# A two-layer convolution kernel: four plane loads moved ahead of a loop's branch, two statistics chunks moved ahead of a phase

## The chip, the core and the metric

The kernel runs on one core of a Trainium2 chip. The metric is device time in microseconds for one execution of the whole program; lower is better. All times of rows are microseconds from the start of the profiled span unless a row says ns.

## What is computed

The input x is 16 images of 64 channels, 224 by 224, in float32. Two residual layers follow each other. Each takes a group norm with 32 groups of two channels, a convolution of what it gives, and adds its own input.

```python
# layer 0: masked 3x3 convolution
x = x + conv3x3(gn(x), weight * masks) + bias
# layer 1: 16 of 64 channels through 1x31, then 31x1 depthwise filters, then 1x1 over all, gelu
v = gn(x)
x1 = dw_31x1(dw_1x31(v[:, :16]))
x = x + gelu(einsum('bchw,oc->bohw', concat(x1, v[:, 16:]), w1) + b1)
```

The statistics of a group norm run over a whole image, so each layer of an image can start only when the one before it is complete.

## The kernel before, in words

**Layout.** An image lies with channel in 64 partitions, and its upper and lower halves of 112 rows in the two halves of the 128 partitions. It is worked in 28 chunks of four rows in each half (CH = 28). The result of the first layer, x1, stays in SBUF as a whole image; its first 16 channels (the planes) are also saved to DRAM, since the long filters need another layout, with image rows in the partitions.

**Phases and turns.** All engines run the same outline: phase, turn, phase, turn, and so on; in the code a turn is called `between`. In `phase(n)` two images are worked at once, chunk by chunk: image n gets the end of its second layer (the 1x1 mix on TensorE, L618 to L629; the gelu on ScalarE, L451 to L461; the addition on VectorE; the store), and image m = n + 1 gets its first layer (normalization on ScalarE, the 3x3 convolution on TensorE, its evacuation and statistics on VectorE). Beside that, the statistics of the first layer of image n + 2 are taken from chunks that are loaded for this alone (`load_stats`, L212). In `between(n)` the 16 planes of image n are filtered: SP loads a plane from DRAM (`load_plane`), ScalarE normalizes it (L503), TensorE does the vertical filter as matmuls with a band matrix (L700, L702), ScalarE copies the result out of PSUM (L509), TensorE does the horizontal filter, VectorE adds a bias (L945), and ScalarE's queue stores the rows in DRAM (L513). SP then loads them back into the image's layout (`load_d`, L241). Twelve of the next statistics chunks (0 to 11) are taken during the turn, in between the planes.

**Order on each engine.** The order of instructions is written out by hand. On VectorE the statistics chunks 0 to 3 stand ahead of the first plane's bias, and chunk c + 4 behind plane c's. On SP, `load_stats` of chunk k waits until VectorE is done with chunk k - 4's buffer or a later one (L213). On ScalarE, `load_stats` for the other half of the partitions stands between plane steps. `store` and `load_x` are split between SP and ScalarE by halves too.

**Loops.** The bodies of phase and turn are unrolled, and one hardware loop runs over images. SP uses `images` (L157), whose loop body is turn, then phase: its way back comes behind a phase's last step, right ahead of the turn's first DMA. The other four engines use `images_turned` (L167), whose loop body is phase, then turn: their way back comes behind a turn, right ahead of the phase's first step. SP's loop runs 14 times, the others' 13 times.

**Lines that the steps touch.** On SP, the last step of a phase issues the last two saves of x1 (`save`, L238), a store (L229), a load of the next image's chunk (L224) and the edge row (`load_edge`, L259). Then comes the branch (L159). The turn begins with waits for all saves of the image and for the last statistics (L350, L352), the first four planes (L355), and the statistics chunks 0 to 3 (L218). At the turn's end SP waits until the filtered rows are in DRAM (L376) and issues six DMAs for the first three chunks of them (L244). The phase starts with `restore` (L253), which waits for the mix of its chunk, `load_d`, and statistics chunks SB and SB + 1 (SB = 12) in halves of 224 KB. On ScalarE the phase starts with the gelu of chunk 0 (L457, L459), the other halves of chunks 12 and 13 (L218), then normalization of chunk 3 and the gelu of chunk 1. On TensorE it starts with three mixes (L627), each waiting for its filtered rows and for the gelu before it, and then goes on with the convolution (L599).

Of the kernel before, what the change touches and what calls it, by code (L numbers as in the profile page):

```python
# [16 lines left out]
def conv_preact_kernel(nc, x, w_co, w_ci, bias0, cmask, imask, k_v, k_h, b_h, b_v, w1t, b1,  # L17
# [26 lines left out]
    DR = 7  # L44
# [8 lines left out]
    with ExitStack() as ctx:  # L53
# [177 lines left out]
        @block.sync  # L231
        def _(sp):
            def save(m, c, k):

                sp.wait_ge(evac_done, m * CH + c + k + EV0)
                for h in range(2):
                    r = HH * h + BL * c
                    sp.dma_start(s_dram[:, r:r + BL * k, :], x1[C * h:C * h + SPLIT, BL * c:BL * (c + k), :]  # L238
                                 ).then_inc(saved, 16)

            def load_d(j):  # L241
                for h in range(2):
                    r = HH * h + BL * j
                    sp.dma_start(x1[C * h:C * h + SPLIT, BL * j:BL * j + BL, :], d_dram[:, r:r + BL, :]  # L244
                                 ).then_inc(d_in[j % DR], 16)

            def restore(n, j):
                sp.wait_ge(mix_done, n * CH + j + 1)
                if j >= 4:
                    sp.wait_ge(sum_done, n * CH + j - 2)  # L250
                for h in range(2):
                    r = HH * h + BL * j
                    sp.dma_start(x1[C * h:C * h + SPLIT, BL * j:BL * j + BL, :], s_dram[:, r:r + BL, :]  # L253
                                 ).then_inc(r_in[j % 4], 16)

            def load_edge(m, h):
                sp.wait_ge(edge_z32[h], m)
                r = HH - h
                sp.dma_start(xe[halves[h], :], x[m][:, r, :]).then_inc(edge_in[h], 16)  # L259

            def load_first(t, u):
                k = 4 * t + u
                if not (isinstance(t, int) and t == 0):
                    sp.wait_ge(stat_used, k)
                for h, half in enumerate(halves):
                    sp.dma_start(first[u][half], x[0][:, bass.ds(HH * h + k * BL, BL), :]
                                 ).then_inc(first_in[u], 16)

            for u in range(4):
                load_first(0, u)  # L270

            for half in halves:
                masks = [m.bitcast(U8).rearrange("a c -> c a") for m in (cmask, imask)]
                for dst, src in ((wco_sb[half], w_co), (wci_sb[half], w_ci), (v[half, B0:B0 + 1], bias0),
                                 (v[half, B1:B1 + 1], b1), (m8[half, 0:1], masks[0]),
                                 (m8[half, 1:2], masks[1])):
                    sp.dma_start(dst, src).then_inc(params_in, 16)
            sp.dma_start(idn, ident).then_inc(params_in, 16)
            sp.dma_start(gavg[:], group_avg).then_inc(params_in, 16)
            sp.dma_start(pick_sb[:], pick).then_inc(params_in, 16)  # L280
            sp.dma_start(sel[:], x1_sel).then_inc(params_in, 16)
            sp.dma_start(bhv[:, 0, :], b_h).then_inc(params_in, 16)
            sp.dma_start(bhv[:, 1, :], b_v).then_inc(params_in, 16)
            sp.wait_ge(prep, 1)
            off = HH - 1
            sp.dma_start(taps[0:SPLIT, off:off + K], k_v).then_inc(taps_in, 16)
            sp.dma_start(taps[SPLIT:2 * SPLIT, off:off + K], k_h).then_inc(taps_in, 16)
            for half in halves:
                sp.dma_start(w1s[half, :], w1t).then_inc(taps_in, 16)

            with sp.Fori(1, CH // 4) as t:
                for u in range(4):
                    load_first(t, u)
            load_edge(0, 1)
            for c in range(6):
                load_x(sp, 0, c, both)
            load_edge(0, 0)
            for k in range(SA0 + 2):
                load_stats(sp, 1, k, both)

            def skew_out():
                sp.wait_ge(taps_in, 64)
                sp.dma_start(skew.ap()[:, :, 0:2 * P],
                             taps.rearrange("f (a k) -> f a k", a=1).broadcast_to([2 * SPLIT, HH, 2 * P])
                             ).then_inc(taps_out, 16)

            def toe_back():
                sp.wait_ge(taps_out, 16)
                sp.dma_start(toe[:], bass.AP(skew, off, [[2 * P, HH], [HH * (2 * P + 1), 2 * SPLIT], [1, TW]])
                             ).then_inc(toe_in, 16)  # L310

            def phase(n, mix, conv, stats):
                m = n + 1
                ahead = SB if mix else SA0
                if mix:
                    for j in range(2):
                        restore(n, j)
                        load_d(j + 3)
                        if stats:
                            load_stats(sp, m + 1, ahead + j, (0,))  # L320
                for j in range(CH):
                    if mix and j + 2 < CH:
                        restore(n, j + 2)
                    if conv and j == CH - 1:
                        save(m, j - 1, 1)
                        save(m, j, 1)
                    if mix:
                        store(sp, n, j, 0)
                        if j + 5 < CH:
                            load_d(j + 5)  # L330
                    if conv:
                        if j + 6 < CH:
                            load_x(sp, m, j + 6, (0,))
                        elif stats:
                            if j + 6 == CH:
                                load_edge(m + 1, 1)
                            load_x(sp, m + 1, j + 6 - CH, (0,))
                            if j == CH - 1:
                                load_edge(m + 1, 0)
                    if stats and j + ahead + 2 < CH:  # L340
                        load_stats(sp, m + 1, j + ahead + 2, (0,))
                    if conv and j and j % 2 == 0:
                        save(m, j - 2, 2)
                    if not mix and j == 1:
                        skew_out()
                    if not mix and j == 3:
                        toe_back()

            def between(n, conv, stats):
                sp.wait_ge(saved, (n + 1) * 16 * (CH + 2))  # L350
                if conv:
                    sp.wait_ge(stat_used, (n + 2) * CH + 3)  # L352

                def load_plane(c):
                    sp.dma_start(zt[:, c % 4], s_dram[c:c + 1].rearrange("a (m p) w -> p (a m) w", m=2)  # L355
                                 ).then_inc(zt_in[c % 4], 16)

                for c in range(4):
                    load_plane(c)
                if stats:  # L360
                    for k in range(2):
                        load_stats(sp, n + 2, k, (0,))
                    for u in (0, 1):
                        sp.wait_ge(o_out[u], 1 + 32 * OU * n)
                    for k in range(2, 4):
                        load_stats(sp, n + 2, k, (0,))
                for c in range(SPLIT - 4):
                    sp.wait_ge(va_done, n * SPLIT + c + 1)
                    load_plane(c + 4)
                    if stats and c + 4 < PB:  # L370
                        load_stats(sp, n + 2, c + 4, (0,))
                if stats:
                    for k in range(PB, SB):
                        load_stats(sp, n + 2, k, (0,))
                for u in range(4):
                    sp.wait_ge(d_out[u], 1 + (n + 1) * 16 * QS)  # L376
                for j in range(3):
                    load_d(j)

            images(sp, phase, between)  # L380
            for u in range(4):
                sp.wait_ge(o_out[u], 1 + 32 * OU * NI)
# [36 lines left out]
        def _(act):  # L419
# [28 lines left out]
            def phase(n, mix, conv, stats):  # L448
# [13 lines left out]

                if mix:
                    gelu(0)
                    if stats:
                        for k in range(SB, SB + 2):
                            load_stats(act, m + 1, k, (1,))
                for j in range(CH):
                    if conv:
                        if j + 3 < CH:  # L470
# [19 lines left out]
            def between(n, conv, stats):  # L490
# [36 lines left out]
                        store_plane(c - 3)  # L527
                for c in range(SPLIT - 3, SPLIT):
                    store_plane(c)

            images_turned(act, phase, between)

# [471 lines left out]
```

## Time and profile before

| what | before |
|---|---|
| runs | 3925.54 us median of 3 (3923.28 to 3942.63) |
| profiled execution | 3925.92 us, span 3924.1 us |
| mean granted TensorE clock | 0.936 |
| busy: TensorE matmul, VectorE, ScalarE, GpSimd | 85%, 74%, 55%, 22% |
| DMA | 892.69 MB, 227 GB/s mean |

The span is what the profile covers; the execution's own time is 1.8 us longer. Busy shares are means over phases and turns, which have different limits, so they say little about one place. In a row of the chain or the timeline the first number is the start, the second the duration, and "SPq L355" is the queue of SP at line 355; "issue" is time in which an engine waited for nothing that the profile shows.

### The profile page before, as it was taken

To read this page: it belongs to the slowest core of one execution; us is meant where nothing else is said; L and a number is where in the kernel's file an instruction comes from. 1 tells how busy PE (TensorE), PEld (TensorE's weight loads), DVE (VectorE), ACT (ScalarE), POOL (GpSimd) and SP (SyncE) were. 2 spreads that over 40 slices of the span, in tenths; PEclk is the share of its full clock that TensorE was granted. 3 is DMA by queue.
4 is the path that set the end of the run, shared out by engine and by line. 5 is a ranking of instruction groups with operands and counts; after the bars stand their busy time and mean duration, and the time that the engine had idled before them with its cause. 6 is when DMAs were issued, how large, how long until landed. Compare 5 with 4: busy or idle time off the path is not lost.

```text
span 3924.1 us, 151494 instructions
## 1 busy us (share of the span) xinstructions
PE 3352.8 (85%) x60162; PEld 2481.2 (63%) x60162; DVE 2892.1 (74%) x4489; ACT 2168.3 (55%) x2834; POOL 871.1 (22%) x484
## 2 busy tenths in 40 slices
PE   1898979889798897979889798897979889798985
PEld 1566656657576576757667676566757666666770
DVE  5666858678596876959779596876959778585863
ACT  1335646556464655646556464655646556465655
POOL 0221313223131221312223131221312223131310
PEclk9998989989899898989989899998989989899995
DMA  9958889887888879889788898879889887886767
GB/s 216 226 129 233 240 214 262 214 243 229 221 257 223 244 222 238 247 213 266 216 242 227 228 259 220 250 220 233 247 216 266 217 244 225 230 253 181 215 175 200
DMA packets 422873, 892.69 MB, mean 227 GB/s; under 512 B 89412, under 2 KB 213444, under 8 KB 422084
## 3 DMA queue, kind: packets, MB, share of 16 engines
q1 hardware_dynamic: 256644, 532.41, 51.2%
q10 hardware_dynamic: 165440, 349.67, 31.4%
q8 instruction: 506, 8.29, 0.9%
q14 instruction: 283, 2.32, 0.2%
HBM read 569.77 MB, written 311.95 MB: 225 GB/s over the span
## 4 chain that ended last, share of the span: by engine, by line
PE 43%; DMA 19%; SPq 17%; issue 10%; DVE 8%; ACTq 2%; ACT 2%; DVEq 0%; POOL 0%; POOLq 0%
PE ps L599 31%; DMA x<-s_x_split 7%; PE ps L627 6%; DMA gt<-in_x 4%; SPq L253 4%; SPq L244 4%; PE ps L700 3%; PE ps L702 3%; DMA s_dw_out<-work 3%; SPq L238 3%; DVE x L866 2%; DMA planes<-s_x_split 2%; SPq L229 2%; DVE st L737 2%; SPq L224 2%
## 5 line engine op out<-in xcount | busy, mean ns | idle before, releaser
L599 PE MATMUL ps<-zh,wt 64*64 64x448 f16 (+1 forms) x34560 | 1845.5, 340 | 61.6 <-DVE x L866 42.3
L599 PEld LDWEIGHTS ps<-zh,wt 64*64 64x64 f16 x34560 | 1222.0, 108 | 586.6 <-issue 282.1
L395 POOL TENSOR_TENSOR zl<-z,zh 128x896 f16<-128x896 f32 x448 | 854.0, 1906 | 2740.0 <-ACT z L429 2733.4
L599 PE MATMUL ps<-zl,wt 64*64 64x448 f16 (+1 forms) x17280 | 1082.6, 338 | 7.2 <-issue 7.2
L599 PEld LDWEIGHTS ps<-zl,wt 64*64 64x64 f16 x17280 | 647.0, 107 | 179.2 <-issue 13.1
L426 ACT ACTIVATE zh<-xt,v 128x896 f16<-128x896 f32 x448 | 509.4, 1137 | 388.7 <-PE ps L599 173.5
L627 PE MATMUL ps<-x,w1n 64*64 64x448 f32 x3584 | 486.6, 608 | 243.8 <-DMA x<-s_dw_out 150.4
L866 DVE SCALAR_TENSOR_TENSOR x<-ps,v,xt 64x448 f32<-64x448 f32 x896 | 612.2, 683 | 13.4
L855 DVE SCALAR_TENSOR_TENSOR gt<-gt,v,x 128x896 f32<-128x896 f32 x224 | 340.6, 1521 | 265.1 <-DMA x<-s_x_split 264.5
L874 DVE BATCH_NORM_STATS2 st<-x 128x6 f32<-128x448 f32 x896 | 516.5, 618 | 15.5
L429 ACT ACTIVATE z<-xt,v 128x896 f32<-128x896 f32 x448 | 501.9, 1120 | 0.0
L855 DVE SCALAR_TENSOR_TENSOR work<-work,v,x 128x896 f32<-128x896 f32 x224 | 347.2, 1550 | 101.7 <-DMA x<-s_x_split 89.6
L503 ACT ACTIVATE planes<-planes,bc 112x448 f32<-112x448 f32 x256 | 192.7, 758 | 394.2 <-DMA planes<-s_x_split 358.5
L737 DVE BATCH_NORM_STATS2 st<-xs 128x6 f32<-128x448 f32 (+1 forms) x448 | 254.4, 613 | 185.1 <-DMA xs<-in_x 184.6
L457 ACT ACTIVATE gt<-ps,v 128x448 f32<-128x448 f32 x224 | 141.6, 632 | 445.3 <-PE ps L627 284.3
L627 PEld LDWEIGHTS ps<-x,w1n 64*64 64x64 f32 x3584 | 151.2, 144 | 355.2 <-issue 261.9
L863 DVE SCALAR_TENSOR_TENSOR x<-ps,v,xt 128x448 f32<-128x448 f32 x448 | 300.4, 671 | 57.7 <-PE ps L599 32.2
L945 DVE TENSOR_TENSOR work<-ps,dbias 112x448 f32<-112x448 f32 x256 | 157.9, 619 | 223.1 <-PE ps L702 159.1
L457 ACT ACTIVATE work<-ps,v 128x448 f32<-128x448 f32 x224 | 141.8, 633 | 308.1 <-issue 162.8
L700 PE MATMUL ps<-toe,planes 112*112 112x127 f32 x1024 | 220.6, 300 | 96.1 <-ACT pa L509 50.8
L459 ACT ACTIVATE work<-ps,v 64x448 f32<-64x448 f32 x448 | 282.1, 630 | 5.7
L459 ACT ACTIVATE gt<-ps,v 64x448 f32<-64x448 f32 x448 | 282.1, 630 | 5.7
(96 smaller groups left out, 2050.0 us busy)
## 6 DMA issues: line engine op xcount, KB each, us to landing
xt<-in_x SPq DMA_DIRECT2D x454, 224.0 KB, 4.3
xt<-in_x ACTq DMA_DIRECT2D x442, 224.0 KB, 4.3
xs<-in_x SPq DMA_DIRECT2D x244, 224.0 KB, 5.0
planes<-s_x_split SPq DMA_DIRECT2D x256, 196.0 KB, 4.0
s_dw_out<-work ACTq DMA_DIRECT2D x256, 196.0 KB, 3.8
x<-s_dw_out SPq DMA_DIRECT2D x896, 56.0 KB, 3.4
x<-s_x_split SPq DMA_DIRECT2D x896, 56.0 KB, 4.1
out_y<-gt ACTq DMA_DIRECT2D x224, 224.0 KB, 4.8
```

The source lines that it names most:

```text
L395: nc.gpsimd.tensor_tensor(zl[:, ring(c), 1:W + 1], z32[:, c % 2], zh[:, ring(c), 1:W + 1], ALU.subtract).then_inc(zl_done, 1)
L426: nc.scalar.activation(zh[:, ring(c), 1:W + 1], xt[:, c % XS], ACT.Identity, bias=col(NB1), scale=col(R1)).then_inc(zh_done, 1)
L429: nc.scalar.activation(z32[:, c % 2], xt[:, c % XS], ACT.Identity, bias=col(NB1), scale=col(R1)).then_inc(z32_done, 1)
L459: ins = nc.scalar.activation(flat(g[halves[h], 2:4]), ps[halves[1 - h], b + 1, 0:N], ACT.Gelu, bias=v[halves[h], BU:BU + 1], scale=1.0)
L599: ins = nc.tensor.matmul(ps[tile_of(h, g), conv_bank(c) + g, e * W:(e + nr) * W], wt[halves[h], hl, 3 * ky + kx, :], zz[halves[h], row:row ...
L627: ins = nc.tensor.matmul(ps[tile_of(h, g), mix_bank(n, j) + g, 0:N], w1n[halves[h], :], x1[halves[h], r:r + 2, :], start=True, stop=True)
L700: nc.tensor.matmul(o[:, m * H:m * H + BAND], planes[0][:, m * HH:(m + 1) * HH], band[:, PAD:TW], start=(m == 0), stop=False, skip_group_ch ...
L737: ins = dve_.bn_stats(st1[:, bass.ds(2 * k + r, 1), :].rearrange("p a s -> p (a s)"), chunk[:, 2 * r:2 * r + 2, :])
L855: dve_.scalar_tensor_tensor(result(j), result(j), col(B0), x1[:, BL * j:BL * j + BL, :], ALU.add, ALU.add).then_inc(sum_done, 1)
L863: dve_.scalar_tensor_tensor(flat(x1[:, r:r + 2, :]), ps[:, b, 0:N], col(SOUT), flat(xt[:, j % XS, 0:2, :]), ALU.mult, ALU.add)
L866: ins = dve_.scalar_tensor_tensor(flat(x1[half, r + 2:r + 4, :]), ps[halves[1 - h], b + 1, 0:N], v[half, SOUT:SOUT + 1], flat(xt[half, j % ...
L874: ins = dve_.bn_stats(st2[:, 2 * j + r, :], x1[:, BL * j + 2 * r:BL * j + 2 * r + 2, :])
```

## The change

In the phase's last step, SP now does the turn's first waits and issues the first four planes; the turn starts without them. The two statistics chunks that SP and ScalarE asked for in the phase's first steps are asked for at the end of the turn: on SP behind the first six loads of filtered rows, on ScalarE behind a new wait for the landing of the first of these rows.

```diff
+            def load_plane(m, c):
+                sp.dma_start(zt[:, c % 4], s_dram[c:c + 1].rearrange("a (m p) w -> p (a m) w", m=2)
+                             ).then_inc(zt_in[c % 4], 16)
...
 (SP, phase)
                         load_d(j + 3)
-                        if stats:
-                            load_stats(sp, m + 1, ahead + j, (0,))
...
                             if j == CH - 1:
                                 load_edge(m + 1, 0)
+                        if j == CH - 1:
+                            sp.wait_ge(saved, (m + 1) * 16 * (CH + 2))
+                            if stats:
+                                sp.wait_ge(stat_used, (m + 2) * CH + 3)
+                            for c in range(4):
+                                load_plane(m, c)
...
 (SP, between)
-                sp.wait_ge(saved, (n + 1) * 16 * (CH + 2))
-                if conv:
-                    sp.wait_ge(stat_used, (n + 2) * CH + 3)
-
-                def load_plane(c):
-                    sp.dma_start(zt[:, c % 4], s_dram[c:c + 1].rearrange("a (m p) w -> p (a m) w", m=2)
-                                 ).then_inc(zt_in[c % 4], 16)
-
-                for c in range(4):
-                    load_plane(c)
...
                 for j in range(3):
                     load_d(j)
+                if stats:
+                    for k in range(SB, SB + 2):
+                        load_stats(sp, n + 2, k, (0,))
...
 (ScalarE, phase)
                     gelu(0)
-                    if stats:
-                        for k in range(SB, SB + 2):
-                            load_stats(act, m + 1, k, (1,))
...
 (ScalarE, between)
                     store_plane(c)
+                if stats:
+                    act.wait_ge(d_in[0], 32 * (CH // DR * n + 1))
+                    for k in range(SB, SB + 2):
+                        load_stats(act, n + 2, k, (1,))
```

## Rows read from the trace of the kernel before

**Rows 1.** The page, part 4: shares of the chain that ended last, by engine.

```profile
PE 43%; DMA 19%; SPq 17%; issue 10%; DVE 8%; ACTq 2%; ACT 2%; DVEq 0%; POOL 0%; POOLq 0%
```

**Rows 2.** Chain in order of time (start, duration), one turn; last row from a late turn.

```profile
985.61 0.47 SPq L259
...
986.58 5.29 issue
...
992.10 0.31 SPq L355
...
994.11 4.89 DMA xs<-in_x
...
1000.70 0.51 SPq L218
...
1001.32 5.27 DMA planes<-s_x_split
1006.82 8.54 DMA gt<-in_x
...
1016.54 0.54 DVE work L945
...
3343.18 5.63 issue
```

**Rows 3.** Windows: length; busy PE, PEld, DVE, ACT, POOL; clock, DMA share, GB/s.

```profile
988.00:994.00 6.00, 4.13 (x82) 2.97 (x74) 1.17 (x8) 0.00 (x0) 0.00 (x0) 1.00 0.24 63
994.00:1018.00 24.00, 15.23 (x108) 14.09 (x109) 11.05 (x20) 11.28 (x18) 0.00 (x0) 0.91 1.05 226
1040.00:1048.00 8.00, 1.77 (x8) 0.34 (x8) 3.18 (x7) 0.44 (x1) 0.00 (x0) 0.55 0.26 72
...
1078.00:1120.00 42.00, 38.52 (x797) 27.01 (x790) 37.06 (x54) 25.47 (x32) 12.83 (x7) 1.00 0.94 273
```

**Rows 4.** Lines 159 and 171, the loops' branches: count, ns min/median/max, first and last start.

```profile
L159 SPq COMPARE_BRANCH  x14: 48/54/55, 511.6 to 3580.2; - x14
...
L171 ACTq COMPARE_BRANCH  x13: 48/54/54, 563.1 to 3394.9; - x13
...
L171 PEldq COMPARE_BRANCH  x1: 4699/4699/4699, 1036.7 to 1036.7; - x1
...
L171 ACTq COMPARE_BRANCH  x1: 54/54/54, 1039.4 to 1039.4; - x1
...
L171 ACTq FUSED_REGOPS  x1: 50/50/50, 1042.2 to 1042.2; - x1
...
L171 POOLq COMPARE_BRANCH  x1: 45/45/45, 986.5 to 986.5; - x1
L171 POOLq FUSED_REGOPS  x1: 59/59/59, 986.7 to 986.7; - x1
```

**Rows 5.** Line 238 from 983.5 to 984.2, the image's last two saves, and their landing.

```profile
L238 SPq DMA_DIRECT2D s_x_split<-x x2: 361/386/412, 983.2 to 983.6; - x2
...
DMA to landing us min/median/max: 4.0/4.4/4.7
```

**Rows 6.** Line 218, all loads of statistics chunks: from issue to landing.

```profile
DMA to landing us min/median/max: 3.3/5.4/12.0
```

**Rows 7.** Chain in order of time, the phase's start behind the same turn.

```profile
1042.33 3.09 DMA x<-s_dw_out
...
1045.54 1.81 PE ps L627 x8
...
1047.56 0.11 ACT gt L457
...
1047.71 0.05 ACTq L218
...
1048.59 0.49 ACTq L218
```

**Rows 8.** Waits of SP's queue from 1034 to 1060: us in total, times, longest.

```profile
SPq L253 <- PE ps L627: 4.8, 3, 1.7
```

More of the change, by code:

```diff
@@ L368, in between @@
                     sp.wait_ge(va_done, n * SPLIT + c + 1)
-                    load_plane(c + 4)
+                    load_plane(n, c + 4)
                     if stats and c + 4 < PB:
```

## The prediction

> **What bounds the kernel now.** I read the page's chain first [rows 1]: matmuls are only 43% of the chain that ended last. SP's queue, DMA landings and bare issue time hold 46%, so the order in which transfers are asked for sets part of the end. Then I followed the chain in order of time through one turn, the place where an image's filter stage stands between two phases [rows 2]. The reader is to see an unbroken sequence there: SP asks for the edge row (L259), spends 5.29 us on the loop's way back, asks for four planes (L355), then for the first statistics chunk; its landing lets VectorE free a buffer, SP asks for chunk 4 and plane 5, ScalarE asks for its half of chunk 6 (8.54 us to land), and only then does VectorE empty the bank that TensorE waits for. Third, the windows [rows 3]: the 16 DMA engines are nearly idle from 988 to 994 (share 0.24), full from 994 to 1018 (1.05, 226 GB/s), and nearly idle again from 1040 to 1048 (0.26). These two holes are what the change fills. Fourth, the way back by itself [rows 4], on SP, ScalarE, TensorE and POOL.
>
> **Part 1, the four planes ahead of SP's way back.** Nothing is added or removed: four DMAs and their two waits change places with the branch. Of the waits, the one for the statistics is long met. The one for the saves is not. In the kernel before it costs nothing, because the way back covers it: the edge row is out at 985.61 + 0.47 = 986.08, the planes go at 992.10, and the last save, issued at 983.59, lands 4.7 us later at 988.3 [rows 2, 5]. After the change that cover is gone. SP stands from 986.1 to 988.3, issues the four planes (992.10 to 994.11, so 2.01 us), and only then starts what took 986.08 to 992.10 = 6.02 us. So:
> - the first planes go 992.1 - 988.4 = 3.7 us sooner;
> - the first statistics chunk, which is what the chain goes through, goes at 988.4 + 2.0 + 6.0 = 996.4 and not 994.1: 2.3 us later. Queued behind the new wait are chunks 0 to 3, plane 4 and all later planes; VectorE, ScalarE and TensorE wait for those.
>
> What is that worth? From 994 to 1018 the DMA engines are full, so I count work and not single landings. Before, that work starts with the planes at 992.1. After, it starts with the chunks at 996.4, 4.3 us later, and is shorter by four planes of 196 KiB, 803 KB at 226 GB/s = 3.55 us. Net +0.75 us a turn. TensorE's earlier first matmuls (it idles after its convolution until the first plane is normalized) buy nothing by themselves, since the release at the stage's middle is VectorE's, after the 8.54 us landing. SP branches 14 times and returns 13 times [rows 4], so 13 x 0.75 = **+10 us**. The bounds: +2.3 x 13 = +30 us if nothing is saved behind the late chunk; below, if all three landings on the chain fell to the quickest of a chunk, 3.3 us [rows 6], the way from save to the last landing would be 8.1 + 3.3 + 1.7 + 0.6 + 3.3 + 0.2 + 3.3 = 20.5 us against 27.1 (988.3 to 1015.4), -6.6 x 13 = -86 us. I take +0.75, since a share of 1.05 is the row nearest to this stretch and says that bytes, not latency, are short there. That the way back grows by the planes moving beside it (it is 5.29 here and 5.63 in the last one shown [rows 2]) stays in the upper bound.
>
> **Part 2, chunks 12 and 13 in the round trip.** SP's two issues move from the phase's first steps to behind the first six loads of filtered rows. SP waits for mix matmuls three times between 1034 and 1060, 4.8 us in all and 1.7 at the longest [rows 8]; two issues take 1.4 us at ScalarE's pace [rows 7], and the statistics that they need are done: price nothing. If that cover went, the first restore would go a microsecond late, and the addition that takes it waits for the gelu anyway.
>
> ScalarE's two issues are another matter. Before, they stood behind the first gelu, whose two later activations ran beside them: price nothing, so moving them saves nothing. After, ScalarE stands ahead of them until the first filtered rows have landed, then issues, then takes its own way back, then does the first gelu. Before, it branched at 1039.4 and was back at 1042.2 [rows 4], 5 us ahead of the mix that it waits for: covered. After [rows 7]:
> - rows landed 1042.33 + 3.09 = 1045.42, 0.1 to see it;
> - two issues with their register work, 1047.71 to 1049.08: 1.37;
> - loop's end and branch 0.14, way back 2.7 to 3.0, then 0.3 to the gelu.
>
> That gives 1050.0 to 1050.3 in place of 1047.56: about +2.7 us. Behind the gelu stand TensorE's second and third mix (one pair of banks serves them all) and then the next convolution, in program order; so the whole phase starts later by this. The way back's price under the new traffic is unknown: four halves of 224 KiB are in flight then. Its ends are ScalarE's own 2.7 us and SP's 5.29; TensorE's branch, taken while DMA was full, held 4.70 [rows 4]. I take 3.0, near ScalarE's own row, as the hole was empty before the halves come. ScalarE branches 13 times and returns 12 times, so 12 x 2.75 = **+33 us**, at most 12 x 5.1 = +61. On the credit side, 918 KB less stand in the phase's own traffic. From 1078 to 1120 TensorE idles 42 - 38.52 = 3.48 us at a DMA share of 0.94 [rows 3]; if the head start gave all that back, part 2 would be 33 - 42 = -9 us. I book nothing: the chunks asked for step by step are the same ones as before in that stretch, and only the two at its beginning are gone.
>
> **Sum.** 3925.92 us of the profiled execution (span 3924.1; the median of the runs is 3925.54, so no correction) + 10 + 33 = 3969 us.
>
> **The rivals.**
> A, the forecast: ScalarE's way back is exposed, the filter stage stays bound by DMA bytes. 3969 us, with its own range 3948 to 3995.
> B, faster: the filter stage is bound by the landings on its chain and not by bytes; with the planes out of the way, chunk 0, plane 5 and the half of chunk 6 land sooner. Place: the turn's chain [rows 2]. Price: up to -6.6 us a turn, 3926 - 86 + 33 = 3873 us. It decides from 33/13 = 2.5 us a turn, and gives over 0.5% from 4.1. For it: the chain does run through these three landings. Against it: the share of 1.05.
> C, no difference: the gelu comes late, but the 918 KB moved into the hole spare the phase its later stalls, 12 x 2.75 of the 3.48 us idle. With part 1, 3926 + 10 = 3936 us. For it: the DMA share there is 0.94. Against it: SP's queue is on the chain in that stretch too, and its issues there do not become fewer.
> D, worse: both ways back stretch under the transfers now beside them. ScalarE's at 5.29 gives +61, SP's late chunk at its bound +30: 4017 us.
> E: a branch back costs next to nothing, so neither part touches anything. Planes go when the saves land, with or without the branch; ScalarE's gelu would be ready at 1045.42 + 0.1 + 1.37 + 0.14 + 0.1 + 0.3 = 1047.4, before 1047.56. 3926 us. POOL's branch is the one row for it, 986.5 to 986.7; SP's 5.29 and ScalarE's 2.7 are against it [rows 2, 4]. The Trainium skill has this price (Advanced Engine Details and Errata, Control Flow Timing: about 108 ns for a compare-and-branch), and by it the sum would be zero; in this trace it holds for POOL alone.
> That the change does not do what it says I exclude: the saves land 3.7 us before the planes go now, so they do go sooner.
>
> **How the numbers follow.** A 0.62, B 0.11, C 0.17, D 0.08, E 0.02. A measurement of this kernel tells about 0.5%, some 20 us, from no change: 3906 to 3946. Faster is B, 0.11. Same is C, E and a twentieth from A's low edge, 0.24. Slower is the rest of A and D, 0.65. The range goes from 3920, which takes in C and E and leaves out B, to 4005, which leaves out most of D.
>
> **What would show it.** Right: planes (L355's successor in the phase) issued just after the last save's landing, some 3.7 us sooner in the turn; the first statistics chunk some 2.3 us later; TensorE's gap ahead of the first filter matmul gone, but the release at the stage's middle no earlier; ScalarE's branch some 6 to 8 us later than before and the first gelu 2 to 5 us behind the end of the first mix, where it is 0.2 now. Wrong, part 1: the half of chunk 6 lands sooner after the saves than 27.1 us by several microseconds. Wrong, part 2: the gelu still starts right behind the mix, or TensorE's idle time from the phase's fifth step on falls by what the start lost.

## The result and the profile after

| | before | after |
|---|---|---|
| median | 3924.41 us of 4 runs (3922.01 to 3942.63) | 3981.06 us of 4 runs (3970.53 to 3986.69) |
| profiled execution, its span | 3925.92 us, 3924.1 us | 3983.94 us, 3982.1 us |

The changed kernel takes 1.0128 times as long, 95% interval 1.0098 to 1.0157. The forecast was 3969 us, slower.

The page of the changed kernel, its parts 3, 4 and 5:

```profile
q8 instruction: 506, 8.29, 0.9%
q14 instruction: 283, 2.32, 0.2%
...
PE 41%; DMA 19%; SPq 18%; issue 10%; DVE 7%; ACT 3%; ACTq 2%; POOL 0%; DVEq 0%; POOLq 0%
...
L458 ACT ACTIVATE gt<-ps,v 128x448 f32<-128x448 f32 x224 | 141.4, 631 | 487.0 <-issue 313.9
```

The shares of the chain hardly differ from [rows 1]: matmul has gone from 43 to 41, SP and ScalarE have one point more each. Such a row does not say where 57 us went. The last row does: ahead of the gelu of an image's half (`gt`) ScalarE now idles longest for "issue", that is, for nothing that the profile shows. Before, it was a mix that ended most of that time:

```profile
L457 ACT ACTIVATE gt<-ps,v 128x448 f32<-128x448 f32 x224 | 141.6, 632 | 445.3 <-PE ps L627 284.3
```

The chain in order of time through the same turn and into the phase behind it (start, duration), beside [rows 2, 7]:

```profile
988.83 5.12 DMA s_x_split<-x
...
994.08 0.32 SPq L257
...
996.21 0.46 SPq L257
...
996.84 3.25 issue
...
1000.36 3.44 DMA xs<-in_x
1003.82 1.16 DVE st L739 x2
...
1005.13 0.48 ACTq L218
...
1011.66 8.18 DMA planes<-s_x_split
...
1046.22 2.59 DMA x<-s_dw_out
...
1049.04 0.48 ACTq L218
...
1049.75 0.48 ACTq L218
...
1050.37 4.73 issue
...
1055.38 0.13 ACT gt L458
...
1061.52 1.77 PE ps L629 x8
```

Two things are to be seen (the way back is the time from a loop's branch to the first instruction of the next pass). At the turn's start, SP stands until the last save has landed (988.83 + 5.12 = 993.95), issues the planes 0.13 us later (L257), and takes its way back, 3.25 us where it was 5.29. At the phase's start, the first filtered rows land at 1048.81, ScalarE issues its two halves, and then 4.73 us pass in which nothing is recorded; the gelu stands behind them, and TensorE's third mix (1061.52) behind the gelu. What the 4.73 us are, the rows of line 171 say (the loop's branch, and the next instruction of the loop's head; count, duration in ns, first and last start):

```profile
L171 ACTq COMPARE_BRANCH  x1: 54/54/54, 1050.3 to 1050.3; - x1
L171 ACTq FUSED_REGOPS  x1: 50/50/50, 1055.1 to 1055.1; - x1
```

The branch is an instruction of 54 ns; the next one starts 4.8 us later. In [rows 4] the same pair stood at 1039.4 and 1042.2, ahead of a mix that ScalarE had to wait for anyway. The Trainium skill (Advanced Engine Details and Errata, Control Flow Timing) puts a compare-and-branch at about 108 ns: this trace disagrees for these loops, with a record of 54 ns and 4.73 us behind it. The Trainium skill (Advanced Engine Details and Errata, ISA Cache) has instructions kept in lines of 16 KB, 256 instructions each; the row of instruction queue q8 above (packets, MB, share of 16 engines) agrees, 8.29 MB in 506 packets, 16.4 KB each; the row of q14 does not, 2.32 MB in 283 packets, 8.2 KB each.

The trace also shows what is fetched while ScalarE stands. Of the rows of instruction queues there is one from 1050.37 to 1055.10, the 4.73 us:

```profile
q14 instruction: 1, 0.01, 0.7%
```

This packet starts at 1053.05 and takes 0.55 us, and ScalarE goes on 1.50 us after its end. In each of ScalarE's twelve ways back of this execution there is exactly one packet of q14; it starts 2.87 us after the branch in the mean, and ends 1.38 to 1.54 us ahead of the next instruction.

The windows, with the columns of [rows 3]:

```profile
992.00:996.00 4.00, 4.00 (x86) 2.98 (x82) 1.86 (x12) 0.00 (x0) 0.16 (x1) 1.00 0.62 190
996.00:1000.00 4.00, 3.29 (x42) 2.64 (x34) 0.00 (x0) 2.57 (x4) 0.00 (x0) 1.00 0.55 158
1000.00:1024.00 24.00, 16.30 (x106) 15.19 (x105) 12.26 (x22) 9.56 (x16) 0.00 (x0) 0.81 0.97 220
1044.00:1052.00 8.00, 1.77 (x8) 0.34 (x8) 2.51 (x5) 0.00 (x0) 0.00 (x0) 0.50 0.40 107
1052.00:1064.00 12.00, 4.25 (x28) 1.55 (x32) 5.96 (x9) 8.52 (x11) 2.19 (x2) 0.50 0.59 145
1088.00:1130.00 42.00, 39.67 (x848) 28.68 (x844) 36.23 (x51) 25.84 (x33) 13.15 (x7) 1.00 0.95 273
```

Both holes are filled, as the change meant: the share at the turn's start is 0.55 to 0.62 where it was 0.24, and around the filtered rows 0.40 to 0.59 where it was 0.26. The kernel got slower all the same. In 1052 to 1064 TensorE works 4.25 us of 12, behind the late gelu: the loss lies there. TensorE's granted clock stands at 0.50 there, its lower level (1.2 GHz), and over the whole execution it falls from 0.936 to 0.923; the table below shows that this adds little, since nearly all of the delay is there at the second mix, and the convolution between third and fourth mix takes no longer (8.04 us, before 8.13).

Means over the twelve turns that both loops come back from (us; each a mean of twelve pairs of rows of a trace). Such a mean is called a stamp from here on:

| | before | after |
|---|---|---|
| first plane issued, after the last save's landing | 3.08 | 0.13 |
| statistics chunk 0 issued, after that landing | 5.17 | 6.24 |
| first statistics of the turn on VectorE | 9.77 | 9.77 |
| first mix of the phase | 55.33 | 55.34 |
| SP's way back | 4.99 | 3.31 |
| ScalarE's way back | 2.95 | 4.86 |
| first gelu, after the first mix's end | 0.24 | 4.80 |
| second mix, after the first mix's start | 4.17 | 8.72 |
| 28th mix, after the first mix's start | 164.86 | 169.79 |
| last save to the next image's | 235.99 | 240.84 |

One gap explains nearly the whole: the gelu starts 4.56 us late, and the image is 4.85 us longer. 12 x 4.85 = 58 us, which is the difference of the profiled executions (3983.94 - 3925.92).

### The profile page after: what moved, and what is told of

Its sections match the earlier page's. It is cut to its first block, busy times and chain, and to the rows that moved or that the text cites. A ratio compares the mean times of both kernels' runs of the same rounds, so it can differ in the third digit from the quotient of the medians.

```text
span 3982.1 us, 151509 instructions
## 1 busy us (share of the span) xinstructions
PE 3365.1 (85%) x60162; PEld 2484.2 (62%) x60162; DVE 2870.5 (72%) x4489; ACT 2163.7 (54%) x2834; POOL 881.6 (22%) x484
## 3 DMA queue, kind: packets, MB, share of 16 engines
q8 instruction: 506, 8.29, 0.9%
q14 instruction: 283, 2.32, 0.2%
## 4 chain that ended last, share of the span: by engine, by line
PE 41%; DMA 19%; SPq 18%; issue 10%; DVE 7%; ACT 3%; ACTq 2%; POOL 0%; DVEq 0%; POOLq 0%
PE ps L601 30%; DMA x<-s_x_split 5%; PE ps L629 5%; SPq L253 4%; SPq L244 4%; PE ps L702 3%; DMA gt<-in_x 3%; DMA s_dw_out<-work 3%; PE ps L704 3%; SPq L238 3%; DMA planes<-s_x_split 2%; SPq L229 2%; DVE x L868 2%; SPq L224 2%; DMA s_x_split<-x 2%
## 5 line engine op out<-in xcount | busy, mean ns | idle before, releaser
L396 POOL TENSOR_TENSOR zl<-z,zh 128x896 f16<-128x896 f32 x448 | 864.5, 1930 | 2789.3 <-ACT z L430 2769.7
L857 DVE SCALAR_TENSOR_TENSOR gt<-gt,v,x 128x896 f32<-128x896 f32 x224 | 325.3, 1452 | 325.4 <-DMA x<-s_x_split 194.3
```

What stands on the lines that cost most here:

```text
L396: nc.gpsimd.tensor_tensor(zl[:, ring(c), 1:W + 1], z32[:, c % 2], zh[:, ring(c), 1:W + 1], ALU.subtract).then_inc(zl_done, 1)
L857: dve_.scalar_tensor_tensor(result(j), result(j), col(B0), x1[:, BL * j:BL * j + BL, :], ALU.add, ALU.add).then_inc(sum_done, 1)
```

## The experiments

Every ratio is against the kernel before on the same chip, run in turn with it. The chips differ (the kernel before had medians of 3931.93, 3932.38 and 3943.18 us on the three that were used), so ratios decide and the stamps of a trace, each from one profiled execution, only place what they show.

| run | what it is | median us | ratio, 95% interval |
|---|---|---|---|
| e1_planes_only | part 1 alone | 3922.31 | 0.9970 (0.9957 to 0.9983) |
| e2_pair_only | part 2 alone | 3989.57 | 1.0149 (1.0130 to 1.0169) |
| e3_sp_pair | SP's half of part 2 alone | 3939.74 | 1.0024 (1.0008 to 1.0040) |
| e4_no_wait | after, without ScalarE's new wait | 3934.18 | 1.0013 (0.9992 to 1.0033) |
| e5_wait_only | before, with that wait alone | 3937.11 | 1.0017 (0.9999 to 1.0035) |
| e12_act_pair | ScalarE's half of part 2 alone | 3976.68 | 1.0094 (1.0074 to 1.0113) |
| e7_turned | SP's way back moved to the phase's start | 3920.41 | 0.9966 (0.9949 to 0.9983) |
| e6_act_asks | part 1; ScalarE asks for chunks 0 to 3 | 3903.38 | 0.9923 (0.9899 to 0.9947) |
| e8_after_hint | after, both loops with a branch hint | 3932.19 | 1.0002 (0.9981 to 1.0022) |
| e9_before_hint | before, with the hint | 3924.48 | 0.9961 (0.9947 to 0.9975) |
| e10_planes_hint | part 1, with the hint | 3909.15 | 0.9911 (0.9889 to 0.9932) |
| e11_act_asks_hint | part 1, ScalarE asks, with the hint | 3913.36 | 0.9921 (0.9900 to 0.9943) |

**The theory and its rival.** Theory: all of the loss is ScalarE's way back, which the new wait uncovers and the new traffic lengthens. Rivals: the new wait alone does it; or the traffic in the filtered rows' round trip does.

**e1_planes_only, e2_pair_only: the two parts apart.**

```diff
 e1_planes_only, against the kernel before (SP)
+                        if j == CH - 1:
+                            sp.wait_ge(saved, (m + 1) * 16 * (CH + 2))
...
+                            for c in range(4):
+                                load_plane(m, c)
...
 e2_pair_only, against the kernel before (SP phase and turn, ScalarE phase and turn)
...
-                            load_stats(sp, m + 1, ahead + j, (0,))
...
+                        load_stats(sp, n + 2, k, (0,))
...
-                            load_stats(act, m + 1, k, (1,))
...
+                    act.wait_ge(d_in[0], 32 * (CH // DR * n + 1))
...
+                        load_stats(act, n + 2, k, (1,))
```

> Part 1 alone: the four planes ahead of SP's way back, the statistics pair where it was. Theory (all of the loss is ScalarE's exposed way back): within 6 us of the kernel before, because in the changed kernel the first mix stands as long after the last save as before (55.3 us), though the planes go 3 us sooner and the first statistics chunk 1 us later. Rival 1 (the forecast's own term): 10 us slower. Rival 2 (the planes help and the pair hides it): over 15 us faster.

> Part 2 alone: the statistics pair behind the filtered rows on SP and ScalarE, the planes behind the way back as before. Theory: the whole loss, 50 to 60 us slower than before, first gelu 4 to 5 us behind the first mix in the 12 turns that return. Rival (the two parts only hurt together, by the transfers of one beside the branch of the other): under 30 us slower.

Part 1 alone is 0.3% faster, some 12 us, more than was expected of it and less than the second rival's 15. SP's way back is 3.29 us, as in after. The table's stamps give the gain no place, as the first mix comes 55.28 us after the last save; but the table's kernel before ran at another time, on a chip that is not on record. The runs of e1's own chip point to the turn: SP asks for the first filtered rows 53.73 and 53.30 us after the last save without part 1 (e2 and e3, whose edit stands behind this point), and 52.01 and 51.76 us with it (e1 and e4). That this is the gain is argued, since no trace of the kernel before was taken on that chip. Its profiled execution (3929.75 us) is the slowest of its twelve, as those of e2 and e3 are. Part 2 alone is the whole loss and a little more, 1.49%; ScalarE's way back is 4.70 us, the gelu 4.65 us behind the mix. The two ratios multiply to 1.0119, within the interval of after, so the parts do not help or hurt each other measurably.

**e3_sp_pair, e12_act_pair: part 2 by engines.**

```diff
 e3_sp_pair, against the kernel before (SP phase, SP turn)
-                        if stats:
-                            load_stats(sp, m + 1, ahead + j, (0,))
...
+                if stats:
+                    for k in range(SB, SB + 2):
+                        load_stats(sp, n + 2, k, (0,))
 e12_act_pair, against the kernel before (ScalarE phase, ScalarE turn)
-                        for k in range(SB, SB + 2):
-                            load_stats(act, m + 1, k, (1,))
...
+                    act.wait_ge(d_in[0], 32 * (CH // DR * n + 1))
+                    for k in range(SB, SB + 2):
+                        load_stats(act, n + 2, k, (1,))
```

> Of part 2 only SP's two halves move into the round trip; ScalarE's stay behind the first gelu. Theory: nothing lost, 3915 to 3928 us, the first gelu 0.24 us behind the first mix. Rival (the transfers in the hole are what costs, by delaying the filtered rows or the restores): 20 us or more slower.

> Of part 2 only ScalarE's half: wait, two halves of 224 KB, branch; SP's halves stay in the phase. Theory (the way back grows with the bytes in flight beside it): between the 2.6 us of the wait alone and the 4.7 to 4.9 us with all four halves, about 3.7; first gelu 3 to 4 us behind the first mix, 35 to 50 us slower than before. Rival (only SP's halves lengthen it): 2.6 us, 25 to 30 us slower; or (it is any transfer at all): 4.7 us, 55 us slower.

SP's half costs 0.24%, about 9 us, where nothing was expected, with ScalarE's way back as before (2.93 us) and the gelu on time (0.24 us). Its place is the phase's fourth mix: 17.36 us behind the first, where before had 16.29. So it is a loss of its own; e8 shows what it is. ScalarE's half costs 0.94%: way back 3.84 us, gelu 3.78 us late, as expected. Line 171 of e12, for the same turn:

```profile
L171 ACTq COMPARE_BRANCH  x1: 54/54/54, 1040.0 to 1040.0; - x1
L171 ACTq FUSED_REGOPS  x1: 50/50/50, 1044.0 to 1044.0; - x1
```

**e4_no_wait, e5_wait_only: traffic without the wait, the wait without traffic.**

```diff
 e4_no_wait, against the changed kernel (ScalarE, turn)
                 if stats:
-                    act.wait_ge(d_in[0], 32 * (CH // DR * n + 1))
                     for k in range(SB, SB + 2):
                         load_stats(act, n + 2, k, (1,))
 e5_wait_only, against the kernel before (ScalarE, turn)
+                if stats:
+                    act.wait_ge(d_in[0], 32 * (CH // DR * n + 1))
```

> The changed kernel without ScalarE's new wait for the filtered rows; its two halves go right behind the last store of a plane. Their buffer is guarded by the count of used chunks, as before. Theory: ScalarE branches before the rows land, its way back is covered again, the gelu follows the mix by 0.24 us; 3915 to 3950 us, where what stands above 3924 is rows landing later behind 459 KB. Rival (the loss is traffic in the round trip, not the place of the branch): 3970 us or more.

> The kernel before with nothing but ScalarE's wait for the filtered rows at the end of its turn; no transfer is moved. Theory A (the branch stands behind the wait, and the transfers beside it lengthen the way back): way back 2.8 to 3.1 us as in the kernel before, since only the six loads of rows move then; first gelu 1.0 to 1.8 us behind the first mix; 12 to 22 us slower. Theory B (the way back is longer for another reason than the transfers of chunks 12 and 13, such as where the code lies): way back 4.5 us or more and 35 us slower.

Without the wait the same bytes move in the round trip, and the kernel is back at the time of before: 1.0013, not told from 1. ScalarE's way back is 3.73 us, but covered; the gelu follows the mix by 0.24 us. The bytes are not free, though: e4 holds part 1, and its median is 12 us above that of e1 on the same chip; the first mix comes 55.96 us after the save, in e1 55.28. With the wait and no bytes the way back is exposed too, but it is 2.55 us, the gelu 1.08 us behind the mix instead of 0.24, and by the 15th mix the phase is where it was (84.63 us against 84.53): 1.0017, 5 us between the medians, where 12 to 22 were expected. The first rival falls, and so does theory B of e5. Line 171 of e5:

```profile
L171 ACTq COMPARE_BRANCH  x1: 54/54/54, 1035.1 to 1035.1; - x1
L171 ACTq FUSED_REGOPS  x1: 50/50/50, 1037.6 to 1037.6; - x1
```

It takes both: the wait that puts the way back behind the rows' landing, and the bytes that stretch it. With no halves in flight it takes 2.55 us, with two 3.84, with four 4.70 to 4.86. The ways back of the same turn in e5, e12 and the changed kernel as windows, with the columns of [rows 3]:

```profile
1035.18:1037.63 2.45, 1.75 (x8) 0.28 (x8) 0.00 (x0) 0.00 (x0) 0.00 (x0) 0.50 0.20 53
...
1040.10:1044.00 3.90, 0.33 (x4) 0.00 (x0) 0.00 (x0) 0.00 (x0) 0.00 (x0) 0.50 0.75 182
...
1050.37:1055.10 4.73, 0.34 (x4) 0.00 (x0) 0.00 (x0) 0.00 (x0) 0.00 (x0) 0.50 0.99 236
```

```diff
+        def hinted(eng, start, end):
+            return nc.Fori(start, end, engines=OrderedEngineSet([eng.engine]), hint_back_edge=True)
...
-            with eng.Fori(0, NI - 2) as n:
+            with hinted(eng, 0, NI - 2) as n:
...
-            with eng.Fori(0, NI - 3) as n:
+            with hinted(eng, 0, NI - 3) as n:
```

> The kernel before with the branch hint and nothing else. In the changed kernel the hint took both ways back to 0.4 us. Theory: planes at the saves' landing, statistics chunk 0 about 3 us sooner behind the saves, first mix 2 to 3 us sooner behind them (turning SP's loop gave 2.4), phases as they were: 25 to 40 us faster. Rival (the turn's end is set by something else): within 12 us.

In e8 the ways back of SP and ScalarE are 0.41 and 0.40 us, the gelu is 0.43 us behind the mix, and the changed kernel stands at 1.0002, the slow end of what was expected. Line 175 of e8 has that branch and the instruction behind it; the third row is q14 on the page of e8, where the changed kernel's had 283:

```profile
L175 ACTq COMPARE_BRANCH  x1: 63/63/63, 1042.0 to 1042.0; - x1
L175 ACTq BRANCH_PREFETCH_HINT  x1: 42/42/42, 1042.5 to 1042.5; - x1
...
q14 instruction: 188, 1.54, 0.1%
```

So 95 packets of q14 are gone with the hint, and no packet of q14 lies in any of the 25 ways back of SP and ScalarE in e8. That the hint brings the changed kernel back to the time of before agrees with the theory, but it is not all that part 2 costs: the hint shortens the turn as well, and e8 gains neither what the hint brings to before (0.9961) nor what it brings to part 1 (e10 below, 0.9911, on another chip). Beside e10, part 2 still costs 0.9%, some 36 us, with no way back left to expose. A second price of part 2 comes to light. The chain of e8 at the phase's start:

```profile
1040.64 1.80 PE ps L633 x8
...
1042.46 0.38 SPq L257
...
1042.88 6.14 DMA x<-s_x_split
...
1049.05 1.16 DVE gt L861
...
1052.66 8.13 PE ps L605 x108
```

The first load of x1 (`restore`, here L257) is issued on time, but lands after 6.14 us, behind SP's two statistics halves on its own queue and ScalarE's beside them. The addition, the evacuation of TensorE's banks and the convolution wait for it: the fourth mix is 18.95 us behind the first, where before had 16.29 and e10 16.36. This is e3's loss too. The first restore takes 1.92 us to land in before, 2.91 in e4 (ScalarE's halves asked for 7 us ahead of it; the fourth mix 16.42 us behind the first), 3.46 in e3 (ScalarE's halves asked for just behind it) and 4.79 in after. Whether it is the place in the queue or the shared DMA engines, no run tells. In the changed kernel it is hidden, since the late gelu gives the restore its time: from the third mix to the fourth it takes 8.04 us, before 8.13.

In e9 ScalarE's way back is 0.40 us, but SP's stays at 3.78 in the mean (4.17 in the turn shown), as the chain shows (branch, gap, next instruction, first plane):

```profile
979.36 0.07 SPq L163
979.43 4.17 issue
983.60 0.04 SPq L163
...
983.92 0.33 SPq L359
```

So the gain was 0.4%, 15 us by the ratio, less than the 25 to 40 us that were expected.

**e7_turned, e6_act_asks: SP's way back elsewhere, and its work elsewhere.** Both also swap which half of the next image's first chunk SP loads; e7 leaves out one of SP's waits for a statistics buffer, which another wait covers.

```diff
 e7_turned, against the kernel before (SP)
...
-            images(sp, phase, between)
+            images_turned(sp, phase, between)
 e6_act_asks, against the kernel with part 1 alone (SP turn, ScalarE turn)
-                    for k in range(2):
-                        load_stats(sp, n + 2, k, (0,))
...
-                    for k in range(2, 4):
-                        load_stats(sp, n + 2, k, (0,))
+                    for k in range(4):
+                        load_stats(act, n + 2, k, (0,))
```

> The kernel before with SP's loop turned as the other engines' is: its way back stands in the round trip of the filtered rows and no longer ahead of the planes (for its first chunk of x, SP loads the other half; SP's wait for the vertical filters ahead of two chunks is left out, since the mix that it waits for comes after them). Theory: planes at the saves' landing, chunk 0 some 3 us sooner, first mix 3 us sooner behind the saves; the first restore 2 to 4 us later, of which the gelu's time hides most: 20 to 40 us faster. Rival (the exposed way back only changes its place): within 12 us of before, or slower.

> Part 1, without part 2, and with ScalarE asking for both halves of the statistics chunks 0 to 3 before the turn, so that SP's way back stands ahead of plane 4 and chunk 4 alone (for its first chunk of x, SP loads the other half). Theory (the turn is bound by the chain that SP's way back opens): plane 5 goes 12 us behind the last save now and 8 or less then, 40 to 60 us faster than before. Rival (bytes bind, and the saves land later behind the 918 KB asked for sooner): saves late by 2 us or more, within 15 us of before.

In e7 the planes go 0.11 us and chunk 0 goes 2.47 us after the save, and the first mix comes 2.45 us sooner than before. But the way back now stands ahead of `restore`: the fourth mix is 19.41 us behind the first, 3.1 later than before. The ratio gains 0.3%, 12 us between the medians, where 20 to 40 were expected and the rival had 12 or less; the stamps, from another chip than those of before, do not place that gain. In e6, chunks 0 to 3 no longer stand behind SP's way back: plane 5 goes 10.86 us after the save (after: 12.07), where 8 or less was expected, the first mix comes at 52.65 us, and the kernel gains 0.8%, 30 us, where 40 to 60 were expected. So the order of issues at the turn's start did cost the kernel before something, with the same bytes to move. e6 also asks for the four chunks sooner, so it does not tell by itself that the cost was SP's way back.

**e10_planes_hint, e11_act_asks_hint: part 1 with the hint.** The edits are those of e1 (or of e6) and of e9 together.

```diff
+            return nc.Fori(start, end, engines=OrderedEngineSet([eng.engine]), hint_back_edge=True)
...
+                            for c in range(4):
+                                load_plane(m, c)
...
 (e11 alone)
+                    for k in range(4):
+                        load_stats(act, n + 2, k, (0,))
```

> Part 1 alone, with the branch hint. Theory (without the way back there is nothing to put the planes ahead of): the same as the hint on the kernel before, within 8 us of it. Rival (the early planes are worth something of their own): 12 us or more faster than the hint on the kernel before.

> Part 1, ScalarE asking for both halves of chunks 0 to 3, and the branch hint. Without the hint it was 0.8% faster than before. Theory (the two gains overlap, since both shorten the stretch from the saves to plane 5): 0.8 to 1.4% faster than before. Rival (they add): 1.6% or more.

e10 is the fastest by its ratio, 0.9911, with e6 and e11 inside its interval; it beats the kernel before by some 34 us and the changed kernel by more. Here SP's way back is 0.41 us in place of e9's 3.78, and the chain of e10 shows what stands ahead of it:

```profile
981.96 4.76 DMA s_x_split<-x
...
986.83 0.32 SPq L261
...
989.03 0.47 SPq L261
...
989.62 0.07 SPq L163
989.69 0.41 issue
...
990.45 3.54 DMA xs<-in_x
```

SP waits for the save, issues four planes, and goes on 0.41 us after the branch; chunk 0 goes 3.35 us after the save (after: 6.24) and the first mix comes at 53.42 us (after: 55.34). The difference to e9 was expected to be under 8 us and is 0.5% by the ratios, 15 us between the medians: the expectation fell, and its rival holds. The packets of q14 show the difference: in e9 one starts 0.9 to 2.4 us behind the branch in each of SP's thirteen ways back; in e10 there is none in a way back, and the last one ahead of it has ended 1.6 to 2.7 us before the branch, while SP stands at the save or issues the planes. That the wait and the planes give the hinted fetch its time is argued from these rows; no run lengthens or shortens them alone. e11 gains 0.8%, at the low end of what was expected, and hardly more than e6 has without the hint: the two gains overlap.

## Why the prediction was right, and where it was wrong

The sign held, and of the likeliest case (A) the part that sets the end: ScalarE's way back is exposed by the new wait (e4, e5) and stretched by the new traffic (e12). A's other half, a turn bound by bytes, did not hold. The sum, 3969, was 15 us short of the profiled execution. That it came so near is in part luck: 10 and 33 us were added for the two parts, and by the medians of e1 and e2 they are -12 and +58. By its steps:

- **Part 2, ScalarE's way back: the term that was mis-sized.** 3.0 us was taken, near ScalarE's own row of 2.7, "as the hole was empty before the halves come". It measured 4.86 us, and the gelu's delay 4.56 us in place of 2.75: 12 x 4.56 = 55 us, not 33. The halves are in flight when the way back starts, so the hole's share before the change was the wrong row to go by; TensorE's 4.70 [rows 4], taken at a DMA share of 0.82, was the near one. SP's 5.29 [rows 2] is near in number alone: it was taken at 0.37, with three packets of q14 and one of q8 in it. The series 2.55, 3.84, 4.70 to 4.86 us (e5, e12, e2 and after) shows it.
- **Part 1: +10 us was wrong.** The planes do go 3 us sooner (3.08 to 0.13; 3.7 was said). Chunk 0 goes only 1.07 us later, not 2.3, since SP's way back shrank from 4.99 to 3.31 us, which the prediction did not have; and chunk 0 then lands in 3.44 us, where it took 4.89 [rows 2]. So VectorE's first statistics come at 9.77 us in both kernels, and the first mix at the same time. By the stamps of before and after part 1 is worth nothing, by e1 it gains 12 us. The step behind the +10, that bytes and not latency are short in the turn, is the one that failed: with the same bytes e6 and e10 gain 0.8 and 0.9%.
- **SP's two issues, "price nothing": wrong in itself, and hidden here.** What was counted was SP's time at issuing; what it cost is the time that the first restore takes to land behind 459 KB of SP's halves and as many of ScalarE's (e3, +0.24%; e8). The step's sentence that the restore would go a microsecond late with time to spare held only because the gelu was late.
- **The credit, booked at nothing: held.** In the last window TensorE idles 2.33 us of 42 where it idled 3.48, so a window alone would credit 1.15 us. The stamps show 0.6 us of it by the eleventh mix (the delay falls from 4.55 to 3.96) and none at the 28th (4.93). Rival C falls.
- **B and E** fall: the half of chunk 6 lands 25.33 us after the last save where it was 25.82 (means of twelve turns; B needed 2.5 us), the longest on the chain is 8.18 us (a plane) where it was 8.54 (a statistics half), and the branch is not free (E). **D** was half true: ScalarE's way back came near its 5.29, SP's did not stretch but shrank.

## What to carry to other kernels

A loop's way back is work on an engine's queue without a record of its own: look for it as "issue" between a branch and the loop's head, and see what covers it before a wait is put ahead of it. A DMA moved into an idle stretch has three prices beside its bytes, all of which were paid here at some place: the wait that paces it, what it does to the landing of the loads behind it, and what its traffic does to a way back. Taking one price away can bring out another, as e8 did. If a hint on the branch can be given, try it with work left ahead of the branch: with the hint alone the kernel gained 0.4%, with part 1 as well 0.9%.

## What the runs showed of the hardware

- ScalarE's way back after a taken branch lengthens with what moves beside it: 2.55 us at a DMA share of 0.19 (e5), 2.95 at 0.39 (before), 3.73 at 0.56 (e4), 3.84 at 0.73 (e12), 4.86 at 0.96 (after).
- Its content is an instruction fetch: in e5, e12 and after each of ScalarE's twelve ways back holds one 8.2 KB packet of q14, and the next instruction comes 1.1 to 1.5 us after the packet's end. With the hint the way back is 0.40 us and holds no such packet. The trace does not name the engine that a packet is for.
- SP's way back fell from 4.99 to 3.31 us (3.29 in e1) when the save's landing and the four planes stood ahead of the branch. More traffic went beside it, not less (DMA share 0.40 before, 0.51 after). In before three packets of q14 and one of q8 fall into each way back, in after one or two of q14 and none of q8; that a fetch which meets fewer others is the reason is argued, and no run moves that alone.
- The hint alone does not make the way back short: 3.78 us on SP in e9 against 0.41 in e10.
